# Scores that come unscaled, and an exponential whose scale is a number in the instruction

## The chip, the core and the metric

The kernel runs on one core of one Trainium2 chip. The metric is the device time of one execution in microseconds (us). One program drives all engines: TensorE (PE) multiplies, VectorE (DVE), ScalarE (ACT) and GpSimd (POOL) do the rest, SyncE (SP) issues the DMAs.

## What is computed

Two layers over x of 4 x 2048 x 256 (B, S, D). The first is a causal linear attention beside a ternary linear map, the second a full softmax attention beside a mixture of experts. The change touches the second layer's attention:

```python
q = x @ Wq + bq          # 16 heads of 16
k = x @ Wk + bk          # 4 key heads, each shared by 4 query heads
v = x @ Wv + bv
scores = jnp.einsum('bghnd,bhsd->bghns', q, k)
attn = jax.nn.softmax(scores / SCALE, axis=-1)     # SCALE = 16 ** 0.5
out = jnp.einsum('bghns,bhsd->bghnd', attn, v)
return out.transpose(...).reshape(B, N, 256) @ Wo + bo
```

x is here the layer-normalised output of the first layer. All is float32.

## The kernel before

The four batches run one after the other, each in two stages.

**Projection stage.** 16 tiles of 128 rows pass through a software pipeline: layer normalisation, the first layer's attention and ternary map, residual, second normalisation, and then one matmul with `w1` (Wq, Wk, Wv and the gate side by side) whose result gets `bias1_row` added and becomes `qkv`. Queries and keys are split into a high and a low float16 part (`qrows`, `ktok`) and turned, so that `q1` and `k1` hold them with 48 rows per head (`SHIFT`): three products of parts per score. The sum of residual and experts goes to DRAM. Some 70 of 512 tiles of row maxima per batch are computed here (`early`).

**Attention stage.** 256 steps per batch: 16 groups (4 blocks of 512 queries by 4 key heads) of 16 steps, each step one block of 128 keys. The order is written out by hand, the same on each engine. PE does in one step: a tile of scores for the row maxima (L1335), two pairs of scores into a ring of two double banks (`scores`, L1438), a second tile for the maxima where the step has one, and the weighting of the values with the step before's probabilities (`weighted`, L1448, float32). The tiles for the maxima are for later queries: `tiles_of_step` spreads 442 of them over the first 237 steps, so that 205 steps have two, 32 have one, and the last 19 have none. VectorE takes the maximum of each bank of such a tile (two per tile, L957, a ring of three banks `m_ps`/`m_read`). GpSimd makes from a finished row of maxima the two rows by which `qrows` subtracts the maximum inside the matmul (L528 to L534), and in steps 6 and 14 of a group PE turns them (L1460) and ScalarE copies them (`shift_rows`, L690). ScalarE's main work is the exponential of each pair of scores, 128x1024 from two PSUM banks to SBUF (L711). It signals `s_read`; `scores(step, pair)` waits for the exponential of the same pair in the step before, and `weighted(step)` for that of pair 1. At the ends of groups sums are copied, turned and divided (L700, L1470, L1060), at the ends of query blocks the output is turned and projected (L1482, L1493).

**Setup.** Ahead of the batches bounds on the norms of queries and keys are computed from `w1` (squares summed over the rows by a matmul, a maximum over columns) and from the largest bias. Before, GpSimd takes the square root of the two maxima, `bound` is the norm times 16 plus the largest bias, one value for queries and one for keys. A multiply and two subtractions with `SPLIT` round it to a power of two (`power`); `upscale` is its reciprocal, and the columns of `w1` and `bias1_row` are scaled by `upscale` times 4096 (`TOP`), queries and keys apart. So scores are large, and the tile `undo`, one value per partition, holds what the exponential has to multiply by: both powers, over 4096 squared, over 4. ScalarE waits for `undo` ahead of all batches.

Of the kernel before, what the change touches and what calls it, by code (L numbers as in the profile page):

```python
# [23 lines left out]
ALU = mybir.AluOpType  # L24
ACT = mybir.ActivationFunctionType
AX_X = mybir.AxisListType.X

P = 128
B, S, D = 4, 2048, 256
H, HD = 16, 16  # L30
# [15 lines left out]
SHIFT = 3 * HD  # L46
ROWS = SHIFT + 2
SHIFT_UNIT = 32768.0
TOP = 4096.0
KBLOCKS = S // 512  # L50
UNIT_TILES = RB * KBLOCKS
PUS = QT * HPAIRS
# [9 lines left out]
SPLIT = 8388609.0  # L62
# [71 lines left out]
def two_layers(nc, x, W_qkv, W_out, W_tern, alpha, bias0, Wq, bq, Wk, bk, Wv, bv, Wo, bo, gate_w, Wu, Wve, Woe, out):  # L134
    ctx = ExitStack()
    with ctx:
        def sb(name, shape, dt=F32):
            return ctx.enter_context(nc.sbuf_tensor(name, shape, dt))

        def sem(name):  # L140
            return ctx.enter_context(nc.semaphore(name))
# [8 lines left out]
        w1 = sb("w1", [P, C, QKV1 + E])  # L150
# [6 lines left out]
        bias1_row = sb("bias1_row", [P, QKV1 + E])  # L157
# [12 lines left out]
        ident_h = sb("ident_h", [P, P], F16)  # L170
        causal = sb("causal", [P, P])
        head_rows = sb("head_rows", [P, 8])
        square_max = sb("square_max", [P, 2])
        bias_max = sb("bias_max", [P, 2])
        bound = sb("bound", [P, 2])
        spread = sb("spread", [P, 2])
        power = sb("power", [P, 2])
        upscale = sb("upscale", [P, 2])
        undo = sb("undo", [P, 1])
        half = sb("half", [P, 2])  # L180
        eps_pick = sb("eps_pick", [P, G])
        odd_even = sb("odd_even", [P, 2])
        expert_no = sb("expert_no", [P, E])
# [59 lines left out]
        osb1 = osb[0][:]  # L243
        rden1 = sb("rden_1", [P, RB, G])
        mx = [sb(f"mx{i}", [P, 2, RB, KBLOCKS + 2]) for i in range(MAX_RING)]
        mmax = [sb(f"mmax{i}", [P, 2, RB]) for i in range(MAX_RING)]
        mrest = sb("mrest", [P, 2, RB])
# [3 lines left out]
        phiqx u0_ps um state at_ps am ot_ps osb den_ps rden on onT_ps onT y0_ps x1 st2 mv2 rstd2 xn2 xn2T_ps xn2T prj_ps u_ps ve_ps  # L251
        qkv qhigh qlow khigh ktok v1 qa_ps qa kt_ps kt topv topi topf dv edv gsum w1st w2nd
        g1 g2 gw tu su sv x1b sg sT_ps sT y1_ps xres
        squares norms_ps square_max bias_max root bound spread power undo scaled early_ps early_read m_ps m_read mmax m1 mrest m2 s_ps s_read av osb1 rden1""".split()
        s = {n: sem("s_" + n) for n in names + ["odd_even"]}
        s_x_in = [sem(f"s_x_in{j}") for j in range(W)]
        s_st_out = [sem(f"s_st_out{j}") for j in range(W)]
# [4 lines left out]
        def bk_(j, i):  # L262
            return banks[:, 4 * j + i, :]
# [3 lines left out]
        def s_entry(b, *what):  # L267

            return b * len(S_AT) + S_AT[what]
# [117 lines left out]
        def _(pool):  # L387
            g = nc.gpsimd
            g.memset(bias1_row[:, QKV1:QKV1 + E], 0.0).then_inc(s["filled"], 1)
            g.memset(minus_half[:], -0.5).then_inc(s["filled"], 1)  # L390
            g.memset(per_unit[:], -1.0 / SHIFT_UNIT).then_inc(s["filled"], 1)
            g.memset(half[:], 0.5).then_inc(s["filled"], 1)
            g.memset(eps_ln[:], EPS_LN).then_inc(s["filled"], 1)
            g.memset(ones[:], 1.0).then_inc(s["filled"], 1)
            g.memset(ident[:], 0.0).then_inc(s["filled"], 1)
# [27 lines left out]
            pool.wait_ge(s["const"], CONSTS)  # L423
            pool.wait_ge(s["w_all"], 16 * LOADS)
            pool.wait_ge(s["odd_even"], 1)
            pool.wait_ge(s["square_max"], 2)
            g.tensor_tensor(square_max[:], square_max[:], half[:], ALU.pow).then_inc(s["root"], 1)
            for b in range(B):

                g.memset(state[0][:], 0.0).then_inc(s["state"], 1)  # L430
# [109 lines left out]
        def _(act):  # L540
# [2 lines left out]
            a.activation(tern_t[:], bk_(0, 0).rearrange("p (c n) -> p c n", c=C), ACT.Copy).then_inc(s["tern"], 1)  # L543
            act.wait_ge(s["const"], CONSTS)
            act.wait_ge(s["eps_rows"], 1)
            act.wait_ge(s["undo"], 1)
            for b in range(B):
                def copy_x(t):

# [154 lines left out]
                for step in range(STEPS):  # L704
                    grp, kc = divmod(step, KC)

                    act.wait_ge(s["av"], b * STEPS + step + 1)
                    for pair in range(2):
                        entry = s_entry(b, "pair", step, pair)
                        act.wait_ge(s["s_ps"], entry + 1)  # L710
                        a.activation(probs[step % PROBS_RING][:, 2 * pair:2 * pair + 2, :], score_banks(entry), ACT.Exp,  # L711
                                     scale=undo[:]).then_inc(s["s_read"], 1)
                    if kc == 0 and grp > 0:
                        take_sums(grp - 1)
                    if kc in SHIFT_AT and grp + 1 < GROUPS:
                        shift_rows(2 * (grp + 1) + SHIFT_AT.index(kc))
# [3 lines left out]
        def _(dve):  # L720
            v = nc.vector
# [24 lines left out]
            for j in range(W):  # L746
                for first in (3, 7):
# [16 lines left out]
            squares = am[0][:, 0:C * NQK_].rearrange("p (c n) -> p c n", c=C)  # L764
# [3 lines left out]
                                   op1=ALU.max).then_inc(s["bias_max"], 1)  # L768
            dve.wait_ge(s["bias_max"], 1)
            for i, some in enumerate(parts):  # L770
                v.reduce_max(bias_max[:, i:i + 1], am[1][:, some], AX_X).then_inc(s["bias_max"], 1)
            dve.wait_ge(s["norms_ps"], 1)
            for i, some in enumerate(parts):
                v.reduce_max(square_max[:, i:i + 1], bk_(0, 2)[:, some], AX_X).then_inc(s["square_max"], 1)
            dve.wait_ge(s["root"], 1)
            dve.wait_ge(s["bias_max"], 3)
            v.scalar_tensor_tensor(out=bound[:], in0=square_max[:], scalar=float(D) ** 0.5, in1=bias_max[:], op0=ALU.mult, op1=ALU.add
                                   ).then_inc(s["bound"], 1)
            dve.wait_ge(s["bound"], 1)
            v.tensor_scalar(bound[:], bound[:], 1e-18, None, ALU.max).then_inc(s["bound"], 1)  # L780
            dve.wait_ge(s["bound"], 2)
            v.tensor_scalar(spread[:], bound[:], SPLIT, None, ALU.mult).then_inc(s["spread"], 1)
            dve.wait_ge(s["spread"], 1)
            v.tensor_tensor(power[:], spread[:], bound[:], ALU.subtract).then_inc(s["spread"], 1)
            dve.wait_ge(s["spread"], 2)
            v.tensor_tensor(power[:], spread[:], power[:], ALU.subtract).then_inc(s["power"], 1)
            dve.wait_ge(s["power"], 1)
            v.reciprocal(upscale[:], power[:]).then_inc(s["power"], 1)
            v.tensor_tensor(undo[:], power[:, 0:1], power[:, 1:2], ALU.mult).then_inc(s["power"], 1)
            dve.wait_ge(s["power"], 3)  # L790
            v.tensor_scalar(undo[:], undo[:], HD ** -0.5 / (TOP * TOP), None, ALU.mult).then_inc(s["undo"], 1)
            for i, some in enumerate(parts):
                v.tensor_scalar(w1[:, :, some], w1[:, :, some], upscale[:, i:i + 1], TOP, ALU.mult, ALU.mult).then_inc(s["scaled"], 1)
                v.tensor_scalar(bias1_row[:, some], bias1_row[:, some], upscale[:, i:i + 1], TOP, ALU.mult, ALU.mult
                                ).then_inc(s["scaled"], 1)
            dve.wait_ge(s["scaled"], 4)

# [755 lines left out]
```

## Time and profile before

| what | us |
|---|---|
| median of 3 runs | 4036.16 (4034.31 to 4037.37) |
| the profiled execution's own time | 4034.57 |
| its span, first to last instruction | 4032.9 |
| ScalarE busy on the exponentials, L711 (2048 of them) | 2154.8 |
| VectorE busy on the maxima, L957 (4096) | 2576.6 |
| PE busy on the weighting, L1448 (8192) | 1093.5 |

A row of a timeline or of the chain gives the start in us from the span's start, then how long the piece is, then the engine and line; "x2" says how many instructions were merged into it. "<-" names what ended the idle time before. Busy times of different engines overlap, so they don't add up to the span.

### The profile page before, as it was taken

The page shows a single profiled execution, that of the slowest core. Times are in us where ns is not written, and L with a number is a line of the kernel's source. Part 1 is how long each engine was busy: PE and PEld are TensorE (multiplying, and loading weights), DVE is VectorE, ACT ScalarE, POOL GpSimd, SP SyncE. Part 2 cuts the span into 40 slices and gives each one's busy share as a digit, 9 for nine tenths or more (in the row PEclk, how much of TensorE's full clock was granted, in tenths as well). Part 3 has the DMA queues.
Part 4 walks back from the last instruction along what each step waited for, and adds up shares of the span by engine and source line. Part 5 has one row for each costly group of instructions (what it writes and reads, how often), then busy time and mean ns, then how long its engine had stood idle before and what let it go on. Part 6 is the DMA issues. An engine that isn't in the chain of part 4 may idle for free.

```text
span 4032.9 us, 68256 instructions
## 1 busy us (share of the span) xinstructions
PE 3586.1 (89%) x26634; PEld 1369.1 (34%) x26634; DVE 3339.4 (83%) x6696; ACT 2730.5 (68%) x3330; POOL 544.4 (14%) x1183
## 2 busy tenths in 40 slices
PE   6999888888899988888889988888888998888888
PEld 3664222221466322222156632222215663222222
DVE  4788999996488899999648889999955888999994
ACT  2335888888333588888933368888883336888888
POOL 4332000000233100000023310000003331000000
PEclk9999999999999999999999999999999999999999
DMA  1000000000000000000000000000000000000000
GB/s 50 15 14 19 1 11 1 11 6 1 14 14 14 19 1 11 1 11 6 1 15 16 14 17 1 11 6 6 6 1 17 14 13 15 1 11 11 1 6 6
DMA packets 43377, 41.95 MB, mean 10 GB/s; under 512 B 8113, under 2 KB 42801, under 8 KB 43057
## 3 DMA queue, kind: packets, MB, share of 16 engines
q1 hardware_dynamic: 43056, 37.57, 3.0%
q8 instruction: 214, 3.51, 0.4%
q14 instruction: 107, 0.87, 0.1%
HBM read 20.78 MB, written 16.78 MB: 9 GB/s over the span
## 4 chain that ended last, share of the span: by engine, by line
PE 65%; DVE 18%; ACT 13%; issue 3%; POOL 1%; ACTq 0%; DVEq 0%; POOLq 0%
PE bank L1448 18%; PE bank L1335 14%; DVE mx L957 13%; ACT am L711 11%; PE bank L1150 3%; PE bank L1263 3%; PE bank L1274 3%; PE bank L1256 3%; PE bank L1438 2%; PE bank L1324 2%; PE bank L1190 2%; PE bank L1137 2%; PE bank L1213 2%; PE bank L1205 2%; PE bank L1493 1%
## 5 line engine op out<-in xcount | busy, mean ns | idle before, releaser
L957 DVE TENSOR_REDUCE mx<-bank 128x1 f32<-128x512 f32 x4096 | 2576.6, 682 | 124.3 <-PE bank L1335 111.7
L711 ACT ACTIVATE am<-bank,undo 128x1024 f32<-128x1024 f32 x2048 | 2154.8, 1114 | 363.8 <-PE bank L1438 358.2
L1448 PE MATMUL bank<-am,v 128*32 128x512 f32 x8192 | 1093.5, 606 | 4.0 <-ACT am L711 2.5
L1335 PE MATMUL bank<-k,q 48*128 48x512 f16 (+2 forms) x4224 | 797.8, 380 | 248.3 <-DVE mx L957 235.3
L1438 PE MATMUL bank<-q,k 50*128 50x512 f16 x4096 | 669.8, 379 | 94.1 <-ACT am L711 76.7
L1335 PEld LDWEIGHTS bank<-k,q 48*128 48x128 f16 x4224 | 198.6, 92 | 1287.4 <-DVE mx L957 1146.3
L1438 PEld LDWEIGHTS bank<-q,k 50*128 50x128 f16 x4096 | 199.5, 94 | 457.5 <-ACT am L711 377.0
L528 POOL TENSOR_TENSOR qrows<-mmax,per_unit 128x8 f16<-128x8 f32 x128 | 29.6, 231 | 2387.2 <-DVE mmax L965 2387.2
L1448 PEld LDWEIGHTS bank<-am,v 128*32 128x32 f32 x8192 | 161.8, 108 | 264.6 <-issue 247.9
L848 DVE TENSOR_TENSOR am<-bank,causal 128x512 f32<-128x512 f32 x256 | 158.9, 683 | 30.1 <-PE bank L1190 30.1
L567 ACT ACTIVATE phik<-bank 128x256 f32<-128x256 f32 x64 | 24.6, 384 | 234.7 <-PE bank L1150 234.7
L1060 DVE RECIPROCAL rden<-bank 128x16 f32<-128x16 f32 x64 | 16.5, 257 | 192.2 <-PE bank L1470 191.2
L592 ACT ACTIVATE osb<-bank 128x256 f32<-128x256 f32 x64 | 24.6, 385 | 220.5 <-PE bank L1230 220.5
L1150 PE MATMUL bank<-wqkv,xnT 128*128 128x512 f32 x256 | 135.6, 655 | 2.0 <-ACT xnT L552 2.0
L1324 PE MATMUL bank<-woe,am 128*128 128x256 f32 x512 | 127.4, 392 | 0.5
L1263 PE MATMUL bank<-wu,xn2T 128*128 128x512 f32 x256 | 126.5, 617 | 0.0
L1274 PE MATMUL bank<-wve,xn2T 128*128 128x512 f32 x256 | 120.9, 594 | 0.0
L618 ACT ACTIVATE qrows<-qkv 128x512 f16<-128x512 f32 x64 | 40.3, 630 | 116.3 <-DVE qkv L883 116.3
L500 POOL TENSOR_TENSOR am<-am,g 128x512 f32<-128x512 f32 x64 | 66.8, 1043 | 384.7 <-DVE g L930 379.2
L1256 PE MATMUL bank<-w,xn2T 128*128 128x392 f32 x256 | 105.1, 535 | 0.4
L1324 PEld LDWEIGHTS bank<-woe,am 128*128 128x128 f32 x512 | 92.0, 189 | 16.3 <-ACT am L648 1.2
L690 ACT ACTIVATE q<-bank 128x512 f16<-128x512 f16 x128 | 76.6, 598 | 17.2 <-PE bank L1460 9.8
(173 smaller groups left out, 3347.2 us busy)
## 6 DMA issues: line engine op xcount, KB each, us to landing
xin<-in_L_attn_x_dram SPq DMA_DIRECT2D x64, 128.0 KB, 2.0
xres_dram<-xn2T SPq DMA_DIRECT2D x64, 128.0 KB, 1.7
yt<-xres_dram SPq DMA_DIRECT2D x16, 512.0 KB, 3.8
out_dram<-yt SPq DMA_DIRECT2D x16, 512.0 KB, 2.9
wqkv<-in_L_attn_W_qkv_dram SPq DMA_DIRECT2D x1, 768.0 KB, 5.5
wu<-in_L_ffn_Wu_dram SPq DMA_DIRECT2D x2, 256.0 KB, 4.5
wve<-in_L_ffn_Wv_dram SPq DMA_DIRECT2D x2, 256.0 KB, 5.0
woe<-in_L_ffn_Wo_dram SPq DMA_DIRECT2D x1, 512.0 KB, 5.4
```

Of the source, the lines that this page charges most:

```text
L711: a.activation(probs[step % PROBS_RING][:, 2 * pair:2 * pair + 2, :], score_banks(entry), ACT.Exp, scale=undo[:]).then_inc(s["s_read"], 1)
L848: v.tensor_tensor(am_rows[j][:, r, :, :, :], bk_(j, r).rearrange("p (c i q) -> p c i q", c=C, i=2), causal[:].unsqueeze(1).unsqueeze(1).br ...
L957: v.reduce_max(mx[pu % MAX_RING][:, side, r:r + rows, column:column + 1] if rows == 1 else mx[pu % MAX_RING][:, side, r:r + rows, column], ...
L1137: last = mm(bk_(j, 3)[:, m * P:(m + 1) * P], wqkv[:, c, m * P:(m + 1) * P], xnT[j][:, c, :], start=c == 0, stop=c == C - 1)
L1150: last = mm(bk_(j, 2), xnT[j][:, c, :], wqkv[:, c, D:3 * D], start=c == 0, stop=c == C - 1)
L1256: last = mm(bk_(j, 0)[:, 0:QKV1 + E], xn2T[j][:, c, :], w1[:, c, :], start=c == 0, stop=c == C - 1)
L1263: last = mm(bk_(j, 1), xn2T[j][:, c, :], wu[:, c, :], start=c == 0, stop=c == C - 1)
L1274: last = mm(bk_(j, 2), xn2T[j][:, c, :], wve[:, c, :], start=c == 0, stop=c == C - 1)
L1324: last = mm(bk_(j, 2)[:, 0:D], sT[j][:, c, :], woe[:, c, :], start=c == 0, stop=c == ER // P - 1)
L1335: last = mm(banks_of_sides[side][:, i * wide:(i + 1) * wide], q1[half, jj, at:at + P], k1[half, jj // 2, key:key + wide], start=True, stop ...
L1438: last = mm(score_banks(entry)[:, side, :], k1[rows, g, key], full[rows, :], start=True, stop=True)
L1448: last = mm(banks[HB * h:HB * (h + 1), O_BANK, :], v1[:, kc, grp % KV, :], probs[step % PROBS_RING][:, h, :], start=kc == 0, stop=kc == KC ...
```

## The change

The bounds on queries and keys are no longer used each for itself. The kernel takes the ratio of the squared bound on keys to that on queries, its fourth root, and rounds that to a power of two, `power[:, 0:1]`. Queries are multiplied by it and keys by its reciprocal. Their product, the score, then is unscaled. The exponential's scale is `HD ** -0.5`, 0.25, a number in the instruction; `undo`, `upscale` and `TOP` are gone, and ScalarE's wait for `undo` with them. In the setup GpSimd's power moves behind VectorE's `bound`, and is of one value instead of two. The line numbers of the changed kernel are smaller by 2 or 3 in the ScalarE part.

```diff
@@ gpsimd
-            pool.wait_ge(s["square_max"], 2)
-            g.tensor_tensor(square_max[:], square_max[:], half[:], ALU.pow).then_inc(s["root"], 1)
+            pool.wait_ge(s["ratio"], 1)
+            g.tensor_tensor(ratio[:, 1:2], ratio[:, 0:1], quarter[:, 0:1], ALU.pow).then_inc(s["root"], 1)
@@ scalar
-            act.wait_ge(s["undo"], 1)
...
                         a.activation(probs[step % PROBS_RING][:, 2 * pair:2 * pair + 2, :], score_banks(entry), ACT.Exp,
-                                     scale=undo[:]).then_inc(s["s_read"], 1)
+                                     scale=HD ** -0.5).then_inc(s["s_read"], 1)
@@ vector
+            v.reciprocal(spread[:, 0:1], bound[:, 0:1]).then_inc(s["inverse"], 1)
+            dve.wait_ge(s["inverse"], 1)
+            v.tensor_tensor(ratio[:, 0:1], bound[:, 1:2], spread[:, 0:1], ALU.mult).then_inc(s["ratio"], 1)
+            dve.wait_ge(s["root"], 1)
...
-            v.tensor_scalar(undo[:], undo[:], HD ** -0.5 / (TOP * TOP), None, ALU.mult).then_inc(s["undo"], 1)
             for i, some in enumerate(parts):
-                v.tensor_scalar(w1[:, :, some], w1[:, :, some], upscale[:, i:i + 1], TOP, ALU.mult, ALU.mult).then_inc(s["scaled"], 1)
+                v.tensor_scalar(w1[:, :, some], w1[:, :, some], power[:, i:i + 1], None, ALU.mult).then_inc(s["scaled"], 1)
```

On VectorE, in the setup between the maxima over the norms and the scaling of the weights, there stood before:

```order
L774 TENSOR_REDUCE square_max<-bank 128x1 [waits s_norms_ps]
L774 TENSOR_REDUCE square_max<-bank 128x1
L777 SCALAR_TENSOR_TENSOR bound<-square_max,bias_max 128x2 [waits s_bias_max,s_root]
L780 TENSOR_SCALAR bound<-bound 128x2 [waits s_bound]
L782 TENSOR_SCALAR spread<-bound 128x2 [waits s_bound]
L784 TENSOR_TENSOR power<-spread,bound 128x2 [waits s_spread]
L786 TENSOR_TENSOR power<-spread,power 128x2 [waits s_spread]
L788 RECIPROCAL upscale<-power 128x2 [waits s_power]
L789 TENSOR_TENSOR undo<-power 128x1
L791 TENSOR_SCALAR undo<-undo 128x1 [waits s_power]
L794 TENSOR_SCALAR bias_row<-bias_row,upscale 128x256
```

The GpSimd step is `s_root`: VectorE waits for it right behind its two maxima. At the same place there stands now:

```order
L773 TENSOR_REDUCE norms<-bank 128x1 [waits s_norms_ps]
L773 TENSOR_REDUCE norms<-bank 128x1
L776 SCALAR_TENSOR_TENSOR bound<-norms,bias_max 128x2 [waits s_bias_square,s_norms]
L779 TENSOR_SCALAR bound<-bound 128x2 [waits s_bound]
L781 RECIPROCAL spread<-bound 128x1 [waits s_bound]
L783 TENSOR_TENSOR ratio<-bound,spread 128x1 [waits s_inverse]
L785 TENSOR_SCALAR spread<-ratio 128x1 [waits s_root]
L787 TENSOR_TENSOR power<-spread,ratio 128x1 [waits s_spread]
L789 TENSOR_TENSOR power<-spread,power 128x1 [waits s_spread]
L791 RECIPROCAL power<-power 128x1 [waits s_power]
L794 TENSOR_SCALAR w<-w,power 128x2x256 [waits s_power]
```

The wait for GpSimd moved behind the bounds, a reciprocal and a product stand ahead of it, and the two products for `undo` are gone. On PE, GpSimd's other work, SyncE and in ScalarE's order nothing moved.

## Rows read from the trace of the kernel before

**Rows 1.** The page: span, and busy time of each engine.

```profile
span 4032.9 us, 68256 instructions
...
PE 3586.1 (89%) x26634; PEld 1369.1 (34%) x26634; DVE 3339.4 (83%) x6696; ACT 2730.5 (68%) x3330; POOL 544.4 (14%) x1183
```

**Rows 2.** Stretches: length, busy PE, PEld, DVE, ACT, POOL, granted clock, DMA, GB/s.

```profile
975.00:1022.00 47.00, 39.09 (x284) 8.45 (x282) 6.22 (x12) 45.21 (x46) 1.03 (x4) 1.00 0.00 1
...
1366.00:2020.00 654.00, 568.01 (x4198) 139.76 (x4196) 572.03 (x956) 560.71 (x558) 18.33 (x91) 1.00 0.02 7
```

**Rows 3.** The page, costliest groups: busy us, mean ns of one, idle before, releaser.

```profile
L957 DVE TENSOR_REDUCE mx<-bank 128x1 f32<-128x512 f32 x4096 | 2576.6, 682 | 124.3 <-PE bank L1335 111.7
L711 ACT ACTIVATE am<-bank,undo 128x1024 f32<-128x1024 f32 x2048 | 2154.8, 1114 | 363.8 <-PE bank L1438 358.2
```

**Rows 4.** Chain, shares by line: the whole span, then 975 to 1022.

```profile
by line: PE bank L1448 18.4%; PE bank L1335 14.2%; DVE mx L957 13.4%; ACT am L711 10.6%; issue 3.4%; PE bank L1150 3.2%; PE bank L1263 2.7%; PE bank L1274 2.6%; PE bank L1256 2.5%; PE bank L1438 2.4%; PE bank L1324 1.9%; PE bank L1190 1.8%;
...
by line: ACT am L711 76.3%; PE bank L1448 7.7%; issue 6.3%; PE bank L1335 3.1%; PE bank L1438 2.1%; DVE mx L957 1.5%; ACT osb L700 1.3%; PE bank L1470 1.3%; ACT q L690 1.0%; ACTq L710 0.1%
```

**Rows 5.** Chain in order of time, one step with two tiles.

```profile
604.53 0.69 DVE mx L957
...
605.27 0.39 PE bank L1335 x2
605.66 0.99 PE bank L1448 x8
606.66 0.37 PE bank L1335 x2
```

**Rows 6.** Chain in order of time, around a step with one tile.

```profile
461.67 2.13 ACT am L711 x2
...
463.84 0.39 PE bank L1438 x2
...
466.20 0.54 issue
```

**Rows 7.** Timeline in a two-tile step: four score matmuls, the exponentials on them.

```profile
604.32 0.60 PE L1438 MATMUL bank<-q,k 50*128 50x512 f16 x4
...
604.81 2.12 ACT L711 ACTIVATE am<-bank,undo 128x1024 f32<-128x1024 f32 x2 [0.49 <-PE bank L1438]
```

**Rows 8.** Timeline in the tail, steps without a tile.

```profile
1000.21 4.16 ACT L711 ACTIVATE am<-bank,undo 128x1024 f32<-128x1024 f32 x4
...
1001.41 0.39 PE L1438 MATMUL bank<-q,k 50*128 50x512 f16 x2 [0.30 <-ACT am L711]
...
1002.73 0.39 PE L1438 MATMUL bank<-q,k 50*128 50x512 f16 x2
```

**Rows 9.** Chain in order of time, the same place in the tail.

```profile
1003.22 1.97 ACT am L711 x2
```

**Rows 10.** Groups of ScalarE's instructions: busy us, mean ns, idle before, releaser.

```profile
L586 ACT ACTIVATE osb<-bank,eps_rows 128x512 f32<-128x512 f32 x64 | 44.0, 687 | 61.0 <-PE bank L1205 61.0
...
L606 ACT ACTIVATE am<-bank 128x512 f32<-128x512 f32 x64 | 38.2, 597 | 0.4
...
L572 ACT ACTIVATE phik<-phik 128x256 f32<-128x256 f32 x64 | 26.7, 418 | 0.0
```

**Rows 11.** Timeline, two neighbours on ScalarE without a tile for scale.

```profile
38.76 0.38 ACT L567 ACTIVATE phik<-bank 128x256 f32<-128x256 f32 x1 [3.87 <-PE bank L1150]
39.04 0.38 ACT L569 ACTIVATE vaug<-bank 128x256 f32<-128x256 f32 x1
```

**Rows 12.** Timeline of the setup.

```profile
28.30 0.71 POOL L427 TENSOR_TENSOR square_max<-square_max,half 128x2 f32<-128x2 f32 x1 [8.30 <-DVE square_max L774]
...
29.94 0.16 DVE L786 TENSOR_TENSOR power<-spread,power 128x2 f32<-128x2 f32 x1
30.13 0.17 DVE L788 RECIPROCAL upscale<-power 128x2 f32<-128x2 f32 x1
...
30.46 0.48 DVE L793 TENSOR_SCALAR w<-w,upscale 128x512 f32<-128x512 f32 x1
```

More of the change, by code:

```diff
@@ L48 @@
 SHIFT_UNIT = 32768.0
-TOP = 4096.0
 KBLOCKS = S // 512
@@ L172, in two_layers @@
         head_rows = sb("head_rows", [P, 8])
-        square_max = sb("square_max", [P, 2])
+        norms = sb("norms", [P, 2])
         bias_max = sb("bias_max", [P, 2])
         bound = sb("bound", [P, 2])
+        ratio = sb("ratio", [P, 2])
         spread = sb("spread", [P, 2])
         power = sb("power", [P, 2])
-        upscale = sb("upscale", [P, 2])
-        undo = sb("undo", [P, 1])
-        half = sb("half", [P, 2])
+        quarter = sb("quarter", [P, 2])
         eps_pick = sb("eps_pick", [P, G])
@@ L253, in two_layers @@
         g1 g2 gw tu su sv x1b sg sT_ps sT y1_ps xres
-        squares norms_ps square_max bias_max root bound spread power undo scaled early_ps early_read m_ps m_read mmax m1 mrest m2 s_ps s_read av osb1 rden1""".split()
+        squares norms_ps norms bias_max bias_square bound inverse ratio root spread power scaled early_ps early_read m_ps m_read mmax m1 mrest m2 s_ps s_read av osb1 rden1""".split()
         s = {n: sem("s_" + n) for n in names + ["odd_even"]}
@@ L391, in _ @@
             g.memset(per_unit[:], -1.0 / SHIFT_UNIT).then_inc(s["filled"], 1)
-            g.memset(half[:], 0.5).then_inc(s["filled"], 1)
+            g.memset(quarter[:], 0.25).then_inc(s["filled"], 1)
             g.memset(eps_ln[:], EPS_LN).then_inc(s["filled"], 1)
@@ L771, in _ @@
                 v.reduce_max(bias_max[:, i:i + 1], am[1][:, some], AX_X).then_inc(s["bias_max"], 1)
+            dve.wait_ge(s["bias_max"], 3)
+            v.tensor_tensor(bias_max[:], bias_max[:], bias_max[:], ALU.mult).then_inc(s["bias_square"], 1)
             dve.wait_ge(s["norms_ps"], 1)
             for i, some in enumerate(parts):
[L774 to L777, printed above, removed]
+                v.reduce_max(norms[:, i:i + 1], bk_(0, 2)[:, some], AX_X).then_inc(s["norms"], 1)
+            dve.wait_ge(s["norms"], 2)
+            dve.wait_ge(s["bias_square"], 1)
+            v.scalar_tensor_tensor(out=bound[:], in0=norms[:], scalar=float(D), in1=bias_max[:], op0=ALU.mult, op1=ALU.add
                                    ).then_inc(s["bound"], 1)
@@ L781, in _ @@
             dve.wait_ge(s["bound"], 2)
-            v.tensor_scalar(spread[:], bound[:], SPLIT, None, ALU.mult).then_inc(s["spread"], 1)
+            v.reciprocal(spread[:, 0:1], bound[:, 0:1]).then_inc(s["inverse"], 1)
+            dve.wait_ge(s["inverse"], 1)
+            v.tensor_tensor(ratio[:, 0:1], bound[:, 1:2], spread[:, 0:1], ALU.mult).then_inc(s["ratio"], 1)
+            dve.wait_ge(s["root"], 1)
+            v.tensor_scalar(spread[:, 1:2], ratio[:, 1:2], SPLIT, None, ALU.mult).then_inc(s["spread"], 1)
             dve.wait_ge(s["spread"], 1)
-            v.tensor_tensor(power[:], spread[:], bound[:], ALU.subtract).then_inc(s["spread"], 1)
+            v.tensor_tensor(power[:, 1:2], spread[:, 1:2], ratio[:, 1:2], ALU.subtract).then_inc(s["spread"], 1)
             dve.wait_ge(s["spread"], 2)
-            v.tensor_tensor(power[:], spread[:], power[:], ALU.subtract).then_inc(s["power"], 1)
+            v.tensor_tensor(power[:, 0:1], spread[:, 1:2], power[:, 1:2], ALU.subtract).then_inc(s["power"], 1)
             dve.wait_ge(s["power"], 1)
-            v.reciprocal(upscale[:], power[:]).then_inc(s["power"], 1)
-            v.tensor_tensor(undo[:], power[:, 0:1], power[:, 1:2], ALU.mult).then_inc(s["power"], 1)
-            dve.wait_ge(s["power"], 3)
-            v.tensor_scalar(undo[:], undo[:], HD ** -0.5 / (TOP * TOP), None, ALU.mult).then_inc(s["undo"], 1)
+            v.reciprocal(power[:, 1:2], power[:, 0:1]).then_inc(s["power"], 1)
+            dve.wait_ge(s["power"], 2)
             for i, some in enumerate(parts):
-                v.tensor_scalar(w1[:, :, some], w1[:, :, some], upscale[:, i:i + 1], TOP, ALU.mult, ALU.mult).then_inc(s["scaled"], 1)
-                v.tensor_scalar(bias1_row[:, some], bias1_row[:, some], upscale[:, i:i + 1], TOP, ALU.mult, ALU.mult
+                v.tensor_scalar(w1[:, :, some], w1[:, :, some], power[:, i:i + 1], None, ALU.mult).then_inc(s["scaled"], 1)
+                v.tensor_scalar(bias1_row[:, some], bias1_row[:, some], power[:, i:i + 1], None, ALU.mult
                                 ).then_inc(s["scaled"], 1)
```

## The prediction

> **What bounds the kernel now.** I read the page first: span and busy shares [rows 1]. No engine is full: TensorE (PE) is busy for 89% of the span, VectorE for 83%, ScalarE for 68%. So an exponential that gets shorter is worth only what of it stands on the chain that ended last. The table by stretches [rows 2] shows two kinds of time in the attention stage. Over one batch's whole stage (1366 to 2020) ScalarE works 561 of 654 us and VectorE 572. In the stage's tail (975 to 1022) VectorE has almost nothing left and ScalarE is busy for 45 of 47 us. The change touches the 2048 exponentials of 128x1024, all in these stages, at 1114 ns each [rows 3].
>
> How many of them end last? The shares of the chain [rows 4] say it: L711 has 10.6% of the span, 427.5 us, and in one tail 76.3% of 47 us, 35.9 us. Four tails are 143 us, which leaves 284 us for the rest of the four stages. All other exponentials, about four fifths of them, run beside something longer.
>
> The code says where those on the chain are. Of the 256 steps of a batch 205 carry two tiles for the row maxima, 32 carry one and 19 none. In a step with two [rows 5] the chain is a loop without ScalarE: one maximum on VectorE (0.69), a hand-off (0.05), the next tile (0.39), the weighting (0.99) and the following tile (0.37), 2.49 us in all. ScalarE fits in and idles. In a step with one tile [rows 6] the chain goes through both exponentials (2.13 us as a pair), then to the second pair of scores (L1438), which needs their bank, and from there to the tile and the weighting. VectorE runs dry behind it: the chain shows 0.54 us of issue ahead of its next maximum. In a step without a tile [rows 8] PE and ScalarE pass the work to and fro.
>
> **The exponential.** Its scale is now a number instead of the tile `undo`. No row shows this exponential with a number. The nearest pair shows what a tile of one value per partition costs: a 128x512 activation from PSUM takes 597 ns without one (L606) and 687 with one (L586) [rows 10], 90 ns more. The 512 further columns between that 687 and the 1114 of L711 cost 427 ns, and 597 + 427 = 1024 ns. The other end: an exponential that has a number for its scale and reads SBUF takes 418 ns for 256 columns [rows 10]. With 768/512 of 427, 640 ns, for the other columns that is 1058 ns, 56 ns less than now. I take 1024, since its rows read PSUM and write SBUF as L711 does, and keep 1058 for the range. The Trainium skill, page "ScalarE: Activation LUTs", section "What ACT_TABLE_LOAD costs", puts each such pointer operand at about 93 ns, which agrees with these rows within 3 ns; by 93 the gain below would be about 1 us larger.
>
> Does the distance between two exponentials shrink too? A pair takes 2.12 to 2.13 us, so the second starts 1.01 us after the first and they overlap by 0.10. Two neighbours that have numbers only overlap by 0.10 us as well: they start at 38.76 and 39.04, and the first is 0.38 long [rows 11]. So the overlap is there with and without the tile and doesn't hide its 90 ns; the distance becomes 0.92 us. A pair then takes 0.92 + 1.02 = 1.94 us, 0.18 less.
>
> **What of it reaches the end.** (a) Outside the tails, 284 us on the chain at 2.13 us a pair are 133 pairs, 33 per batch, near the 32 steps with one tile. 133 x 0.18 = 24.0 us. What is late next there? From the first scores to the exponential on them 0.49 us pass (604.32 to 604.81 [rows 7]), and the pair ends 1.94 us after that, at 2.43. PE's own work up to the point where it waits for it is a weighting (0.99), a tile (0.39) and six matmuls of scores (0.60 for four [rows 7]), at most 2.3 us. So PE still waits for ScalarE, if by little, and VectorE's 0.54 us is larger than 0.18. The saving stands.
> (b) In the tails [rows 8], an exponential that starts at 1000.21 ends at 1001.32. The scores into its bank start at 1001.41, then comes the weighting, then the next scores at 1002.73, and the exponential on those starts at 1003.22 [rows 9]. From end to start that is 1.90 us, none of it touched. With the pair of 2.12 behind it the loop takes 4.02 us for two steps, 2.01 each; ScalarE alone would need the same. After the change ScalarE alone needs 2 x 0.92 = 1.84, the loop (1.90 + 1.94)/2 = 1.92. So a step saves 0.09, not 0.18: 18 distances x 4 batches x 0.09 = 6.5 us. The bound above is 0.17 each, 12 us.
> (c) Steps with two tiles: nothing. The cover is the loop of VectorE and PE [rows 5], 2.49 us against two distances of ScalarE, 2.02. If that cover went, the 0.18 would count there as well. The turning and projecting of the output and the first layer hold no L711: nothing.
>
> **The setup** is serial and runs once. The square root on GpSimd becomes one fourth root of one value, also there [rows 12]: equal. On VectorE a small step that waits for the one ahead of it costs 0.19 us (29.94 to 30.13). Two of them, a reciprocal and a product, now go in ahead of the GpSimd step. From the last reciprocal to the scaling of the weights it was 0.33 us (30.13 to 30.46), with the two products for `undo` between; now it is one wait, 0.20. The squaring of the biases lies in VectorE's wait for the norms. Sum 0.38 - 0.13 = 0.25; bounds -0.1 (a root of one value is quicker than of two) and +0.6 (a fourth root is slower). I take +0.3. What stands behind the GpSimd step, a memset and the rstd of the first tile, waits for VectorE anyway. ScalarE loses its wait for `undo`, but its first work waits for the first transposed tile, so that is worth nothing.
>
> **Sum.** 24.0 + 6.5 - 0.3 = 30.2 us. The profiled execution took 4034.57 us (span 4032.9), and the median of the runs is 4036.16, 1.6 above. So 4004.4 for the profiled one, and 4006.0 as the median: 0.75% faster.
>
> **Rivals.**
> 1. The 90 ns vanish between neighbours: each exponential ends 0.09 earlier, but the distance stays 1.01. For: the overlap without a tile is read from narrower shapes than L711. Against: it is the same 0.10 at both [rows 11]. A pair saves 0.09, a step of the tail 0.045: 133 x 0.09 + 72 x 0.045 - 0.3 = 15 us, 4021. The section of the Trainium skill named above also lets back-to-back activations overlap by about 93 ns, the size of the operand's price; who takes the one to be the other arrives here.
> 2. The steps with one tile give nothing, as PE closes the gap. For: the margin of 2.43 against 2.3. Against: 2.3 adds up whole matmuls that follow each other closer than that, and the 0.54 us of VectorE [rows 6]. Only the tails stay: 6.5 - 0.3, 4030, within 0.2%.
> 3. All of it is saved, in the loop of the tail too: 427.5 us at 1.065 an exponential are 401, x 0.09 = 36 us, and steps where ScalarE is a close second may add some: 3998.
> 4. The exponential takes 1058 ns: 30.5 x 56/90 = 19 us, 4017.
> 5. Slower, by TensorE's clock. It is granted in full (1.00, 2.4 GHz) in the attention stages [rows 2]. If the new rhythm of PE's pauses left it at half (1.2 GHz) in some of them, the three PE pieces of a two-tile step (0.39 + 0.99 + 0.37 = 1.75 us [rows 5]) would take twice as long. At 30.2/1.75, 18 such steps of 820, the gain is gone; 30 of them give 4058. Against: the clock is full even in the tail, where PE waits most, and the change shortens its waits.
> 6. No effect, as the exponential with a number takes as long as with a tile: 4036. Against: [rows 10].
>
> **How the numbers follow.** Chances: forecast 0.68 (its own range 4000 to 4012), unchanged distance 0.08, nothing from one-tile steps 0.05, all saved 0.06, 1058 ns 0.07, slower 0.02, no effect 0.04. The range 3997 to 4021 holds the forecast, cases 3 and 4 and half of case 1, some 0.85. About 0.2%, 8 us, is what a measurement of this kernel can tell from no change. The forecast and cases 1, 3 and 4 are faster than that, 0.89, and a part of case 2 makes it 0.90; within it 0.08, slower 0.02.
>
> **What would show it.** The exponentials at a mean of 1024 ns; pairs in the tail 1.92 us apart instead of 2.01; the loop of two-tile steps still 2.49 us; VectorE's idle time ahead of the maxima, now 124.3 us [rows 3], smaller by some 20 us; the attention stage of a batch 7 to 8 us shorter, the first layer as before, the first normalised tile 0.3 us later. The forecast is wrong if the distance of two exponentials stays at 1.01 us, if PE is no longer held by them in the one-tile steps, or if the granted clock moves.

## The result, and the profile after

| | before | changed |
|---|---|---|
| median, us | 4036.29 (4034.31 to 4037.37, 4 runs) | 4011.06 (4009.46 to 4011.5, 4 runs) |
| ratio | | 0.9937, 95% interval 0.9920 to 0.9955 |
| profiled execution, us | 4034.57, span 4032.9 | 4009.46, span 4007.6 |

The changed kernel is 25.2 us faster. The forecast was 30.2 us, 4006.0, in a range from 3997 to 4021; on another chip the changed kernel came out at 0.9935 (`e12_changed_again`, below).

The page of the changed kernel, against [rows 1] and [rows 3]:

```profile
span 4007.6 us, 68256 instructions
...
PE 3584.0 (89%) x26634; PEld 1366.7 (34%) x26634; DVE 3332.2 (83%) x6697; ACT 2557.1 (64%) x3330; POOL 543.0 (14%) x1183
...
L958 DVE TENSOR_REDUCE mx<-bank 128x1 f32<-128x512 f32 x4096 | 2568.6, 682 | 116.1 <-PE bank L1336 109.2
L708 ACT ACTIVATE am<-bank 128x1024 f32<-128x1024 f32 x2048 | 1973.9, 1023 | 492.9 <-PE bank L1439 487.0
```

The exponential takes 1023 ns instead of 1114. ScalarE works 181 us less on it and idles 129 us more ahead of it: the gain of one engine is mostly idle time now. The chain's shares by line over the whole span, against [rows 4]:

```profile
by line: PE bank L1449 19.4%; PE bank L1336 14.8%; DVE mx L958 14.1%; ACT am L708 8.4%; PE bank L1151 3.2%; issue 3.1%; PE bank L1264 2.7%; PE bank L1275 2.6%; PE bank L1257 2.5%; PE bank L1439 2.4%; PE bank L1325 1.9%; PE bank L1191 1.9%; 
```

The exponentials' share fell from 10.6% to 8.4%. The same places in order of time: a step with two tiles (against [rows 5]), the step with one tile of [rows 6], and the tail ([rows 9]).

```profile
458.78 0.69 DVE mx L958
459.47 0.05 issue
459.52 0.39 PE bank L1336 x2
459.91 0.99 PE bank L1449 x8
...
461.55 1.95 ACT am L708 x2
463.49 0.05 issue
463.54 0.39 PE bank L1439 x2
...
994.09 1.79 ACT am L708 x2
...
995.92 1.93 ACT am L708 x2
997.84 0.04 issue
997.89 1.79 ACT am L708 x2
```

The pair of exponentials is 1.95 us long where it was 2.13, and the loop of VectorE and PE is as it was. In the tail two steps take 3.80 us (from 994.09 to 997.89) where they took 4.02. The setup, against [rows 12]:

```profile
28.75 0.16 DVE L783 TENSOR_TENSOR ratio<-bound,spread 128x1 f32<-128x1 f32 x1
29.09 0.55 POOL L425 TENSOR_TENSOR ratio<-ratio,quarter 128x1 f32<-128x1 f32 x1 [9.10 <-DVE ratio L783]
...
29.67 0.15 DVE L785 TENSOR_SCALAR spread<-ratio 128x1 f32<-128x1 f32 x1 [0.76 <-POOL ratio L425]
...
30.44 0.49 DVE L794 TENSOR_SCALAR w<-w,power 128x512 f32<-128x512 f32 x1
```

The scaling of the weights starts at 30.44, before at 30.46. The setup costs nothing.

**Where the 25 us are.** I took the distance between the first exponentials of neighbouring steps from their starts in both traces. In ns, for the kinds of steps (the next step in brackets):

```
place of the step               before          changed         saved  per batch
one tile, no copy near          2010 (2411)     1823 (2419)      179      19
one tile and copy of rows       2668 (2239)     2485 (2243)      179       5
one tile, sums copied, step 0   2487 (1994)     2300 (1981)      ~165      2
one tile, behind a copy, 7/15   2074 (2492)     2074 (2491)        1       4
one tile, sums turned, step 2   2338 (2861)     2338 (2862)        0       2
two tiles, the middle value     2490            2490               0     205
no tile, mean of 18             2107            1991             116      18
```

Eleven of the 19 in the first row have the next step shown; ahead of a copy of rows the next is 2741 and 2748, and two of the 19, both at step 1 of a group, save only 95 and 155. Two-tile steps near copies, divisions and projections are longer than 2490, but by the same amount in both kernels. The last row is from the first batch; over all four the mean of the tail's distances falls by 112 ns.

From the step numbered 3 of a batch to its last group the stage takes 612.6 to 612.9 us before and 607.9 to 608.2 after, in four batches together 19.2 less. The last group takes 32.2 before and 30.5 after (32.4 and 30.7 in one batch each), together 6.8 less. The sum is 26.0; the stages between differ by under 1 us, in both directions, and so do the first three steps of a batch.

The tail without tiles begins three steps ahead of the last group. Split there, as the prediction splits it, the steps with tiles give 17.5 us in the four batches, and the tail, up to its last exponential, 8.5.

### The profile page after: what moved, and what is told of

Its sections match the earlier page's. It is cut to its first block, busy times and chain, and to the rows that moved or that the text cites. A ratio compares the mean times of both kernels' runs of the same rounds, so it can differ in the third digit from the quotient of the medians.

```text
span 4007.6 us, 68256 instructions
## 1 busy us (share of the span) xinstructions
PE 3584.0 (89%) x26634; PEld 1366.7 (34%) x26634; DVE 3332.2 (83%) x6697; ACT 2557.1 (64%) x3330; POOL 543.0 (14%) x1183
## 4 chain that ended last, share of the span: by engine, by line
PE 67%; DVE 18%; ACT 10%; issue 3%; POOL 1%; ACTq 0%; DVEq 0%; POOLq 0%
PE bank L1449 19%; PE bank L1336 15%; DVE mx L958 14%; ACT am L708 8%; PE bank L1151 3%; PE bank L1264 3%; PE bank L1275 3%; PE bank L1257 3%; PE bank L1439 2%; PE bank L1325 2%; PE bank L1191 2%; PE bank L1138 2%; PE bank L1214 2%; PE bank L1206 2%; PE bank L1494 1%
## 5 line engine op out<-in xcount | busy, mean ns | idle before, releaser
L958 DVE TENSOR_REDUCE mx<-bank 128x1 f32<-128x512 f32 x4096 | 2568.6, 682 | 116.1 <-PE bank L1336 109.2
L708 ACT ACTIVATE am<-bank 128x1024 f32<-128x1024 f32 x2048 | 1973.9, 1023 | 492.9 <-PE bank L1439 487.0
L526 POOL TENSOR_TENSOR qrows<-mmax,per_unit 128x8 f16<-128x8 f32 x128 | 29.5, 230 | 2371.3 <-DVE mmax L966 2371.3
```

Of the source, the lines that this page charges most:

```text
L958: v.reduce_max(mx[pu % MAX_RING][:, side, r:r + rows, column:column + 1] if rows == 1 else mx[pu % MAX_RING][:, side, r:r + rows, column], ...
```

## The experiments

Theory A: the gain is the 90 ns of the operand, on those exponentials behind which nothing else is late, which are counted in the table above. A direct test of its first half is to put the operand back and to leave all else changed.

### The operand alone

```diff
--- changed kernel
-                                     scale=HD ** -0.5).then_inc(s["s_read"], 1)
+                                     scale=quarter[:, 0:1]).then_inc(s["s_read"], 1)
```

> The changed kernel with one edit: the exponential's scale is read from the tile quarter (0.25 in every partition) instead of being a number; setup and values stay those of the changed kernel. Theory A (the gain is the operand of the exponential, nothing else): the exponential is 1114 ns again, pairs in the tail 2.01 us apart, 4036 us, all 25 us given back. Rival B (the scaled-down values or the new setup have a part in it): the time stays below 4033.

4036.78 us, ratio 0.9999 (0.9990 to 1.0009). Its row:

```profile
L708 ACT ACTIVATE am<-bank,quarter 128x1024 f32<-128x1024 f32 x2048 | 2154.9, 1114 | 364.1 <-PE bank L1439 359.0
```

All is given back, with the new values of the scores and the new setup in place. The reverse:

```diff
--- kernel before
-                                     scale=undo[:]).then_inc(s["s_read"], 1)
+                                     scale=HD ** -0.5 / (TOP * TOP)).then_inc(s["s_read"], 1)
```

> The kernel before with one edit: the scale is a number (0.25 over 4096 squared) instead of the tile undo; setup and scaling of the weights as before, so the factor of the rounded powers is left out of the exponential's argument and its values are not those of the reference. Theory A: 1023 ns and 4011 us, as the changed kernel. Rival B: over 4014 us, the difference being what setup and values bring.

4008.03 us, ratio 0.9929 (0.9912 to 0.9946), and 1023 ns. This kernel leaves a factor out of the exponential's argument. Its interval holds the changed kernel's 0.9937. Setup and values have no part in the gain that these intervals, some 4 and 7 us either way, could show; rival B is out.

### Twice the operand

```diff
--- e1_tile_scale
-                                     scale=quarter[:, 0:1]).then_inc(s["s_read"], 1)
+                                     bias=zero_col[:], scale=quarter[:, 0:1]).then_inc(s["s_read"], 1)
...
```

> As e1_tile_scale, with a second tile of one value per partition, zeros as the bias. Theory A: 90 ns more again, 1204 ns and 1.10 us from one exponential to the next. A step with one tile costs 0.18 more (26 of 32 steps, and the 4 after a copy of shifted rows now too): 30 x 4 x 0.18 = 21.6 us. In the tail ScalarE alone needs 2.20 a step, its loop with PE (1.90 + 2.30)/2 = 2.10, so 0.19 more: 72 x 0.19 = 13.7 us. 4036 + 35 = 4071. Rival C (one fetch serves both operands): 1114 ns and 4036.

4069.54 us, ratio 1.0078 (1.0062 to 1.0095).

```profile
L710 ACT ACTIVATE am<-bank,zero_col,quarter 128x1024 f32<-128x1024 f32 x2048 | 2335.3, 1205 | 239.2 <-PE bank L1441 226.3
```

Again 91 ns for one more such operand, so rival C is out, and 33 us for the second (4069.54 - 4036.78) where theory A gave 35. The steps with two tiles still take 2490 ns as their middle value: they take 0.18 us more of ScalarE's work without a cost, as it still idles in them. Where a copy or the end of a group lengthens such a step, the next one is shorter by as much.

### A still shorter exponential

```diff
--- changed kernel
...
-                        a.activation(probs[step % PROBS_RING][:, 2 * pair:2 * pair + 2, :], score_banks(entry), ACT.Exp,
+                        a.activation(probs[step % PROBS_RING][:, 2 * pair:2 * pair + 2, 0:448], score_banks(entry)[:, :, 0:448], ACT.Exp,
```

> The changed kernel with the exponential over 448 of each 512 columns (the last 64 hold ones, written once per batch), 7/8 of the work and 107 ns less each; an eighth of the probabilities is left out of the result. It asks how much further the chain would give. Theory A (after the change ScalarE still ends last in the one-tile steps, with margin): pair 1.94 to 1.73, 26 x 4 x 0.21 = 22 us, in the tail (1.90 + 1.73)/2 = 1.81 a step, 72 x 0.1 = 7 us: 3982. Rival D (PE's own work is late next in one-tile steps, 2.3 us against 2.43): only 7 to 10 us, 4002.

3995.87 us, ratio 0.9897 (0.9881 to 0.9914); against the changed kernel's 0.9937 that is some 16 us. It lies between the two. The tail did as theory A has it: the last group takes 28.6 us instead of 30.5. But the plain one-tile steps gave nothing: 1751 and 2491 ns make 4242, as 1823 and 2419 did. (The five with a copy of rows gave 0.15 us each.) This is the timeline of the same step (a matmul of scores x4 with a pause in it, the maximum, the tile):

```profile
464.12 0.90 PE L1442 MATMUL bank<-q,k 50*128 50x512 f16 x4
464.31 1.89 DVE L961 TENSOR_REDUCE mx<-bank 128x1 f32<-128x512 f32 x3 [0.46 <-PE bank L1339]
...
465.06 0.10 PEld L1339 LDWEIGHTS bank<-k,q 48*128 48x128 f16 x2 [0.34 <-DVE mx L961]
465.06 0.39 PE L1339 MATMUL bank<-k,q 48*128 48x512 f16 x2
```

The exponentials end early enough, and the scores are issued, but the tile behind them needs a bank that VectorE reads from 464.31 to 465.00 (0.69). The same two rows in the kernel before and in the changed kernel:

```profile
463.13 2.64 DVE L957 TENSOR_REDUCE mx<-bank 128x1 f32<-128x512 f32 x4 [0.46 <-PE bank L1335]
...
464.07 0.38 PE L1335 MATMUL bank<-k,q 48*128 48x512 f16 x2
```

```profile
463.01 2.48 DVE L958 TENSOR_REDUCE mx<-bank 128x1 f32<-128x512 f32 x4 [0.46 <-PE bank L1336]
...
463.77 0.38 PE L1336 MATMUL bank<-k,q 48*128 48x512 f16 x2
```

Before, VectorE would have let the tile start at 463.13 + 0.69 + 0.05 = 463.87, and it started at 464.07: a margin of 0.20 us. In the changed kernel that is 463.75 against 463.77. The change used up 0.18 of the 0.20. It is not PE's own work (rival D) that is late next but VectorE, by 0.02 us.

### Where a one-tile step stands

The four steps that gave nothing stand behind a copy of shifted rows. The chain there in the kernel before:

```profile
632.81 0.56 ACT q L690
633.37 0.04 issue
633.42 2.13 ACT am L711 x2
635.55 0.04 issue
635.59 0.39 PE bank L1438 x2
```

VectorE's timeline at the same place of the kernel before:

```profile
635.21 1.29 DVE L957 TENSOR_REDUCE mx<-bank 128x1 f32<-128x512 f32 x2 [0.79 <-PE bank L1335]
```

And the chain in the changed kernel:

```profile
631.28 0.61 ACT q L687
631.88 0.05 issue
631.93 0.39 PE bank L1439 x2
632.32 0.99 PE bank L1449 x8
633.32 0.37 PE bank L1336 x2
```

Before, the pair was on the chain, but VectorE, which had idled 0.79 us behind the copy, freed the tile's bank at 635.21 + 0.69 + 0.05 = 635.95, and the tile started at 635.96. Now the chain passes beside the pair, and nothing is saved. So I moved those steps:

```diff
--- changed kernel, tiles per step
...
+    for n in range(STEPS - 1):
+        if n % KC - 1 in SHIFT_AT and (counts[n - 1], counts[n], counts[n + 1]) == (2, 1, 2):
+            counts[n], counts[n + 1] = 2, 1
...
```

> The changed kernel, with the one-tile steps that stand right behind a copy of shifted rows moved one step later (4 per batch). They gained nothing from the shorter exponentials, since the tile behind them waits for VectorE, which started late after the copy. Theory A (it is the place that makes a one-tile step worth less): there a one-tile step costs 2.07 and the next 2.49, elsewhere 1.82 and 2.42, so 0.32 per move: 4 x 4 x 0.32 = 5 us below the changed kernel, 0.9925 of the kernel before. Rival E (a one-tile step is worth the same everywhere): no change, 0.9937.

4001.53 us (3999.52 to 4009.34), ratio 0.9909 (0.9893 to 0.9926). The interval just holds theory A's 0.9925 and leaves out 0.9937. That the place counts, and how much, is read from the distances: four moves save 0.28 to 0.32 us per batch each, as expected. But the rule also moved a fifth step, 7 of group 12, right behind a projection, where a one-tile step had been worth more, and lost 0.28. In the profiled execution, the slowest of the four, that leaves 0.65 us per batch from the third step on, and not the 1.3 of the expectation. The median lies lower than either, by more than these distances explain. In the profiled execution the steps 0 to 2 took 9.1 us in three batches and 7.5 in the fourth; a few us of the difference may lie there, but the faster executions have no trace, so it stays open. From the same table of distances it followed where they should stand:

```diff
--- changed kernel, tiles per step
+ONE_TILE = {KC * g + 3 for g in range(1, GROUPS - 1)} | {KC * g + 9 for g in range(GROUPS - 1)} | {12, 28, 44}
+COUNTS = [0 if n >= FILLED else 1 if n in ONE_TILE else 2 for n in range(STEPS)]
...
```

> The changed kernel with the 32 one-tile steps of a batch placed by hand: in 14 groups the step 3, right after the division of the sums, where two-tile steps take 2.86 us since the loop of VectorE and PE catches up; the others at step 9 of a group (15) and step 12 (3). Every row of maxima is still finished two steps ahead of its use. Theory A, from the distances in the changed kernel: a one-tile step at 3 saves 2.86 - 1.82 + 0.07 = 1.11 us against two tiles, at 9 or 12 0.74, where the present places save 21.7 us per batch in all. 14 x 1.11 + 18 x 0.74 = 28.9, so 7.2 per batch and 29 us in all: 0.9866 of the kernel before. Rival F (the 0.37 at step 3 is a debt that VectorE's division leaves and that is paid in the next step): only the bad places are mended, 1.9 per batch, 7 us.

3980.35 us, ratio 0.9859 (0.9842 to 0.9875); forecast 0.9866. ScalarE's timeline over steps 2, 3 and 4 of group 2, in the changed kernel (starts 453.12, 456.20, 459.06, 461.55), and in the later `e11_places`, which has the same steps here:

```profile
453.12 1.94 ACT L708 ACTIVATE am<-bank 128x1024 f32<-128x1024 f32 x2 [0.55 <-PE bank L1439]
456.20 1.94 ACT L708 ACTIVATE am<-bank 128x1024 f32<-128x1024 f32 x2 [1.14 <-PE bank L1439]
459.06 1.94 ACT L708 ACTIVATE am<-bank 128x1024 f32<-128x1024 f32 x2 [0.92 <-PE bank L1439]
461.55 2.85 ACT L708 ACTIVATE am<-bank 128x1024 f32<-128x1024 f32 x3 [0.55 <-PE bank L1439]
```

```profile
450.84 1.94 ACT L711 ACTIVATE am<-bank 128x1024 f32<-128x1024 f32 x2 [0.55 <-PE bank L1442]
453.91 3.77 ACT L711 ACTIVATE am<-bank 128x1024 f32<-128x1024 f32 x4 [1.14 <-PE bank L1442]
458.15 1.02 ACT L711 ACTIVATE am<-bank 128x1024 f32<-128x1024 f32 x1 [0.47 <-PE bank L1442]
```

From the exponential of step 3 to that of step 5 it was 461.55 - 456.20 = 5.35 us with two tiles in step 3, and is 458.15 - 453.91 = 4.24 with one: 1.11 saved, as expected. The four exponentials now run without a pause. Rival F, a debt paid later, is out.

### The tail

```diff
--- changed kernel, PE's order in the last 13 steps of a batch
...
-                    if step >= 1:
+                    if step >= 1 and free(step + 1):
+                        weighted(step - 1, range(G // 2))
+                        scores(step + 1, 0)
+                        weighted(step - 1, range(G // 2, G))
+                    elif step >= 1:
                         weighted(step - 1)
...
```

> The changed kernel; in the last 13 steps of a batch PE issues the next step's first scores between the two halves of the weighting (4 + 4 matmul passes) instead of behind it. Theory A (the tail is bound by the loop exponential, scores, weighting, scores, exponential, 3.80 us for two steps): the loop gets 0.5 us shorter and ScalarE alone is the bound, 1.83 a step instead of 1.90: 13 x 4 x 0.07 = 3.6 us below the changed kernel. Rival G (ScalarE alone was the bound already): no change.

4044.51 us, ratio 1.0017 (1.0007 to 1.0026): 33 us slower than the changed kernel. The reason stands in its timeline:

```profile
1004.38 1.05 PE L1449 MATMUL bank<-am,v 128*32 128x512 f32 x4
...
1005.36 0.39 PE L1439 MATMUL bank<-q,k 50*128 50x512 f16 x2
...
1005.68 1.05 PE L1449 MATMUL bank<-am,v 128*32 128x512 f32 x4
```

Half a weighting, two heads in four passes, takes 1005.36 - 1004.38 = 0.98 us, and the whole, four heads in eight passes, 0.99 [rows 5]. The four heads write four bands of 32 rows and run side by side, so the split doubles the weighting, and a step of the tail takes 2.61 us.

> e6_one_tile_at_3 and e7_tail_split together. Theory A: the two savings touch different steps and add, 29 + 4 = 33 us below the changed kernel, 0.9857 of the kernel before. Under the rivals 7 us or less.

4016.81 us, ratio 0.9951 (0.9934 to 0.9967): 28 us below `e7_tail_split` and 36 above `e6_one_tile_at_3`. The two parts add, the second with the other sign than expected.

With the weighting whole and behind these scores, and the second one-tile step of three groups at another place:

```diff
--- e6_one_tile_at_3
+ONE_TILE = ({KC * g + 3 for g in range(1, GROUPS - 1)} | {KC * g + (7 if g in (4, 8, 12) else 9) for g in range(GROUPS - 1)}
+            | {12, 28, 44})
...
-                        scores(step, pair)
+                        if pair == 1 or step < TAIL:
+                            scores(step, pair)
+                    if TAIL <= step + 1 < STEPS:
+                        scores(step + 1, 0)
```

> e6_one_tile_at_3 with two edits. In groups 4, 8 and 12 the second one-tile step stands at 7, right behind the projection, where the changed kernel's distances give 2.77 - 1.82 + 0.07 = 1.02 us against 0.74: 12 x 0.28 = 3.4 us. In the last 13 steps of a batch PE issues the next step's first scores ahead of the whole weighting, which stays undivided (the divided one took 0.98 us per half): the loop of the tail then is ScalarE alone, 1.84 a step instead of 1.90, 52 x 0.06 = 3 us. Theory A: 6.5 us below e6_one_tile_at_3, 0.984 of the kernel before. Rival H (scores that wait for an exponential ahead of the weighting hold PE up for longer than they save): tail steps above 1.90 us.

4022.78 us, ratio 0.9974 (0.9962 to 0.9985). Rival H holds, for a reason that I had not seen:

```profile
990.18 0.39 PE L1443 MATMUL bank<-q,k 50*128 50x512 f16 x2 [0.82 <-ACT am L712]
...
990.50 1.07 PE L1453 MATMUL bank<-am,v 128*32 128x512 f32 x8
...
991.50 0.39 PE L1443 MATMUL bank<-q,k 50*128 50x512 f16 x2
991.63 1.94 ACT L712 ACTIVATE am<-bank 128x1024 f32<-128x1024 f32 x2 [0.59 <-PE bank L1453]
```

The exponential of a step waits for `av`, the weighting of two steps before, since there are two buffers of probabilities; here it is released by L1453, the weighting, not by the scores. The weighting now waits behind scores that wait for an exponential: by the chain 1.03 + 0.04 + 0.39 + 1.04 + 0.02 = 2.52 us a step, 2.53 by the distances, where the old order takes 1.90. And then PE's clock fell, as the stretches show:

```profile
985.00:996.00 11.00, 7.59 (x54) 1.69 (x58) 0.38 (x1) 8.63 (x10) 0.00 (x0) 0.97 0.00 0
996.00:1025.00 29.00, 24.77 (x102) 3.19 (x94) 0.00 (x0) 15.61 (x17) 0.00 (x0) 0.50 0.00 1
```

PE waited 0.82 us in each step, and from about 995 on it was granted half its clock, 1.2 GHz; a step took 3.62 us. The same happened in three of the four batches of this execution, which at 4031.73 us is the slowest of the seven; in the fourth batch PE waited as long and kept the full clock. That is the mechanism of the slower rival in the prediction. The changed kernel's tail has no such waits: PE's are 0.26 and 0.13 us there, and its clock stayed at 1.00.

### What the places are worth without the number

The table of places of `e9_places_and_order`, put into `e1_tile_scale`, with the order of the tail as it was:

```diff
--- e1_tile_scale, tiles per step
+ONE_TILE = ({KC * g + 3 for g in range(1, GROUPS - 1)} | {KC * g + (7 if g in (4, 8, 12) else 9) for g in range(GROUPS - 1)}
+            | {12, 28, 44})
+COUNTS = [0 if n >= FILLED else 1 if n in ONE_TILE else 2 for n in range(STEPS)]
...
```

> The one-tile steps placed as in e9_places_and_order, but the exponential's scale from a tile as in e1_tile_scale, and the old order in the tail. It separates the placing from the shorter exponential. Theory A, from the distances of the kernel before: a one-tile step saves 0.93 at 3 (2.86 + 2.49 against 2.01 + 2.41), 0.84 at 7 and 0.56 elsewhere, the present places 17.0 per batch, the new ones 14 x 0.93 + 3 x 0.84 + 15 x 0.56 = 23.9: 28 us below the kernel before, 4009, 0.993. So the two changes add: 25 from the number, 28 from the places. Rival I (they overlap): e9_places_and_order and this differ by less than 20 us.

4006.96 us, ratio 0.9928 (0.9913 to 0.9944): 29 us below the kernel before, 28 expected. Rival I was put as a difference to `e9_places_and_order`, which its order of the tail has spoilt; the difference to `e11_places`, with the old order, takes its place. The last comparison, the changed kernel and `e11_places` on one chip:

> The places of e9_places_and_order with the old order in the tail, so the changed kernel with nothing but the one-tile steps moved. Up to the last group e9_places_and_order took 0.9 us per batch less than e6_one_tile_at_3, and that is what is left of it: 4 us below e6_one_tile_at_3, 0.985 of the kernel before, and some 34 us below the changed kernel.

> The changed kernel once more, on the chip of e11_places, so that the two can be compared directly: 0.9937 of the kernel before, as when it was first timed.

| | median, us | ratio to before |
|---|---|---|
| before | 4037.12 | |
| e12_changed_again | 4010.48 | 0.9935 (0.9922 to 0.9949) |
| e10_places_tile_scale (other chip) | 4006.96 | 0.9928 (0.9913 to 0.9944) |
| e11_places | 3974.44 | 0.9842 (0.9829 to 0.9856) |

The changed kernel with the one-tile steps moved is 36 us faster than the changed kernel and 63 us faster than the kernel before. The number and the places add, and a little more. By the medians the number is worth 32.5 us with the places (4006.96 - 3974.44, on two chips), by the spans of the profiled executions 29.5 (4002.8 - 3973.3), against 25.2 without; rival I is out. The distances of the two show why: each one-tile step now saves 0.18 us, since none stands behind a copy of rows or at step 2 any more, and the steps with tiles give 21.5 us in four batches instead of 17.5. In its profile VectorE's idle time ahead of the maxima is 91.3 us, in the changed kernel 116.1:

```profile
L961 DVE TENSOR_REDUCE mx<-bank 128x1 f32<-128x512 f32 x4096 | 2568.9, 682 | 91.3 <-PE bank L1339 81.2
```

## Why the prediction came out as it did

**The exponential, 1024 ns.** Measured 1023. The pair 597 and 687 [rows 10] gave the price, 90 ns; measured are 91, and the second operand of `e3_scale_and_bias_tiles` cost the same. The other end, 1058, came from an exponential that reads SBUF and was not needed. The Trainium skill, page "ScalarE: Activation LUTs", section "What ACT_TABLE_LOAD costs", puts such an operand at about 93 ns; the 91 measured here are 2 ns less.

**The distance, 0.92 us.** Measured 0.90 or 0.92 between the two of a pair (0.997 or 1.013 before). The overlap does not hide the operand, so the first rival is out.

**(a) One-tile steps, 24.0 us: mis-sized, it is 17.5.** The saving per step was right, 179 ns for 180. The number of steps was taken from the chain's share, 284 us / 2.13 = 133 pairs, and was 26 per batch, 104, two of them with less than the full saving. By the table of distances that makes some 18 us; the rest are single delays of 0.28 us, which both kernels show in one batch or another. The chain counts what was last, also where something else was late in the same moment: the four pairs per batch behind a copy, and some three more per batch around the copied sums and the first steps, which I did not follow one by one.

The margin was checked in one place only, and against the wrong partners. One was PE's own work (2.3 against 2.43). The other was VectorE's 0.54 us of "issue" [rows 6], read as VectorE running dry. It is not idle there, but in a maximum that starts at 466.13 and takes 0.69:

```profile
466.13 1.29 DVE L957 TENSOR_REDUCE mx<-bank 128x1 f32<-128x512 f32 x2 [0.36 <-PE bank L1335]
```

The partner was VectorE's reading of the bank for the next tile, with 0.20 us of margin. That the step still saved its full 0.18 was luck as far as the reasoning goes: `e4_narrow_exp` shows that it just fitted.

**(b) The tail, 6.5 us: too small, it is 8.1,** and 8.5 up to the last exponential. Two steps take 3.80 us where 3.84 were expected. The loop was read right, but the 1.90 us from the end of an exponential to the next start took 1114 ns, the mean of all, for the exponential at 1000.21, and in the trace that one lasts 1141 ns. So the untouched part is 1.86, and before the change ScalarE alone was the bound. 0.11 us a step over 18 steps and four batches instead of 0.09 is the difference.

**(c) Two-tile steps, nothing.** Right: 2490 ns in both, also with the exponential 91 ns longer and 108 ns shorter.

**The setup, +0.3 us: wrong, it is 0.** The two steps ahead of GpSimd cost what was expected, 0.2 each, and 0.13 came back at the end. But the root is 0.16 us shorter for one value than for two (0.55 against 0.71), which the text had as a bound only, and the step behind `bound` took 0.20 us and not 0.30.

**The sum.** 17.5 + 8.5 = 26.0, less under 1 us in the stages between and in the first steps of a batch, makes the 25.2 measured. The forecast of 30.2 had (a) 6.5 too large, (b) 2.0 too small and the setup 0.3 too dear, and the stages between were not in it. So errors of both signs are in it, and that the total lies only 5 off is in part luck. Of the signs named ahead, the attention stage of a batch got some 6.5 us shorter and not 7 to 8, and VectorE's idle time ahead of the maxima fell by 8 us (124.3 to 116.1), not 20.

Of the rivals the second had a true core: something does close the gap in one-tile steps, but 0.02 us after the gain was in. The fourth is out by the 1023 ns. The fifth was seen in `e9_places_and_order` only.

## What to carry to other kernels

The share of a line in the chain bounded what the faster line gave; the gain is the sum over places of the smaller of the saving and the margin to what is late next. So group the steps by what they contain, take each kind's distance, and for each find which semaphore would have come second, before multiplying. Where work can be placed freely among steps, as the 32 one-tile steps here, place it where the distances show the most slack to be won: that was worth more (36 us) than the change itself (25 us) and needed no new code on any engine.

## What the runs showed of the hardware

- Each operand that is a tile of one value per partition costs an activation 90 to 91 ns, the first and the second alike: 1023, 1114, 1205 ns. Back to back it shows in full in the distance too: 0.91, 1.00 and 1.10 us.
- Matmuls onto four bands of 32 output rows run side by side: two heads 0.98 us, four heads 0.99. The Trainium skill, page "TensorEngine Tiling (Array Packing)", section "Available Configurations", lists 128x32 as four tiles, and by its section "Key Properties" different tiles work in parallel; this trace agrees.
- In `e9_places_and_order` PE waited 0.82 us of each 2.53, and the granted clock fell to half in three of four batches, 11 to 14 us after the new order began; in the fourth it stayed full. In the changed kernel's tail, with waits of 0.26 and 0.13 us, it stayed full in all four.
- The first three steps of a batch take between 7.5 and 9.1 us, and the first layer's stage, from the last exponential's start to the next batch's first, 343.8 to 346.7 us, over all these kernels, with the half-clock stretches of the first layer at other places. This is of the size of the differences between executions of one kernel; that it makes them is not shown, as each kernel has one trace.
